# Selective scan: the copy of the first batch's sum one state sooner, and D*xc added in the middle of the sum over states

## What was changed

Two edits. ACT's copy of banks 6 and 7 moves from its iteration 18 to its iteration 17, so it stands between decay(17) and copy_c(17); its wait is the same. On PE the D*xc matmuls leave state 0: the one for the first half of the tokens is issued at state 7, that for the second half at state 9, each just ahead of that state's own sum and behind its wait for POOL's product. The identity matmul of state 0 now carries start=True. The number of instructions is the same.

```diff
@@ -43,6 +43,7 @@
 Y_GATED = NS + 6
+SKIP_AT = (7, 9)
@@ -552,15 +553,16 @@
                         if g:
                             pe.wait_ge(sem["y_copied"], at(pair, "y_copied", 1))
+                    if n in SKIP_AT:
                         pe.wait_ge(skip_ready, 1)
-                        for c in range(NC):
-                            mm(ps[:, 6 + c, :], skip[:, :], xc[:, g, c * CH:(c + 1) * CH], start=True, stop=False)
+                        c = SKIP_AT.index(n)
+                        mm(ps[:, 6 + c, :], skip[:, :], xc[:, g, c * CH:(c + 1) * CH], start=False, stop=False)
                     for c in range(NC):
...
                         m = mm(ps[:, 6 + c, :], ident, hc_slot(k)[:, c * CH:(c + 1) * CH],
-                               start=False, stop=(n == NS - 1))
+                               start=(n == 0), stop=(n == NS - 1))
@@ -903,7 +905,7 @@
-                    if k == NS + 2:
+                    if k == NS + 1:
 
                         act.wait_ge(sem["y_summed"], at(pair, "y_summed", NS))
                         act.activation(y_sum, banks(6), ACT.Copy).then_inc(sem["y_copied"], 1)
```

## What the kernel has to compute

```python
dA = jnp.exp(dt[..., None] * A)
dBu = dt[..., None] * Bm[:, :, None, :] * xc[..., None]
def step(h, inp):
    dA_t, dBu_t, C_t = inp
    h = dA_t * h + dBu_t
    y = jnp.einsum('ben,bn->be', h, C_t)
    return (h, y)
y = jnp.moveaxis(ys, 0, 1) + D_param * xc
y = y * silu(z)
```

## The kernel as it stood

| | |
|---|---|
| median of 3 runs | 1581.47 us (1581.17 to 1583.72) |
| the profiled execution: its own time | 1581.86 us |
| its span in the trace | 1580.1 us |
| mean granted clock of PE | 0.953 |
| the scan's 32 steps in the trace | pair 0: about 79 to 202 us; the next pairs some 389 us apart |

### One profiled run, no edit

The page is one execution under the profiler, slowest core; times in us unless marked ns, Lnnn a source line. Parts: engine busy times, 40 slices in busy tenths (PEclk is TensorE's granted clock), DMA queues, the critical chain, the costliest instruction groups (busy, mean ns, idle before and its releaser), DMA issues. The chain is left out here.

```text
span 1580.1 us, 16806 instructions
## 1 busy us (share of the span) xinstructions
PE 1388.4 (88%) x5782; PEld 572.7 (36%) x5802; DVE 1059.8 (67%) x1210; ACT 692.8 (44%) x983; POOL 425.8 (27%) x262
## 2 busy tenths in 40 slices
PE   6978889989978889999897888999989778899897
PEld 2222233346422223325632222332563322333265
DVE  3498955674559895567465987556736698756673
ACT  0465543244246554325416555432541655543344
POOL 3257710022006670002101766000300186500040
PEclk9989999998999999999898999999989899999998
DMA  8200020000000002000000000200000000020000
GB/s 251 75 0 1 0 60 8 1 0 1 14 0 0 1 1 68 1 0 1 1 14 0 0 1 1 67 1 1 2 1 14 0 1 0 4 51 0 1 2 14
DMA packets 24693, 26.03 MB, mean 16 GB/s; under 512 B 4610, under 2 KB 21794, under 8 KB 24098
## 3 DMA queue, kind: packets, MB, share of 16 engines
q1 hardware_dynamic: 24002, 20.61, 4.5%
q10 hardware_dynamic: 608, 4.34, 0.9%
HBM read 20.73 MB, written 4.21 MB: 16 GB/s over the span
## 5 line engine op out<-in xcount | busy, mean ns | idle before, releaser
L410 POOL TENSOR_TENSOR scratch<-scratch 128x1024 f32<-128x1024 f32 x124 | 296.1, 2388 | 460.4 <-DVE scratch L1092 241.5
L1092 DVE TENSOR_TENSOR_SCAN scratch<-ps,scratch 128x1024 f32<-128x1024 f32 x128 | 292.2, 2283 | 5.5 <-ACT ps L876 5.5
L562 PE MATMUL ps<-scratch,consts 128*128 128x512 f32 x512 | 248.8, 608 | 5.5 <-POOL scratch L410 3.3
L424 POOL TENSOR_TENSOR work<-work,rmax 128x512 f32<-128x512 f32 x64 | 67.4, 1053 | 618.2 <-DVE rmax L1218 618.2
L876 ACT ACTIVATE ps<-steps,vec 128x1024 f32<-128x1024 f32 x128 | 143.1, 1118 | 172.4 <-DVE scratch L1092 172.4
L1120 DVE TENSOR_TENSOR scratch<-scratch,ps 128x1024 f32<-128x1024 f32 x108 | 131.8, 1221 | 118.3 <-PE ps L621 114.4
L918 ACT ACTIVATE scratch<-ps 128x1024 f32<-128x1024 f32 x108 | 108.8, 1022 | 182.4 <-PE ps L608 182.4
L1084 DVE TENSOR_TENSOR scratch<-steps,ps 128x1024 f32<-128x1024 f32 x128 | 156.3, 1221 | 41.5 <-PE ps L533 30.6
L533 PE MATMUL ps<-bc,pick 128*128 128x512 bf16 x244 | 77.9, 398 | 83.1 <-DVE scratch L1084 82.7
L883 ACT ACTIVATE scratch<-ps 128x1024 f32<-128x1024 f32 x128 | 128.8, 1006 | 37.6 <-PE ps L544 37.6
L608 PE MATMUL ps<-h_odd,w 64*128 64x512 f32 x512 | 140.9, 636 | 3.8 <-ACT scratch L918 3.7
(11 more groups left out here) (195 smaller groups left out, 1666.2 us busy)
## 6 DMA issues: line engine op xcount, KB each, us to landing
steps<-routed_table SPq DMA_DIRECT2D x128, 64.5 KB, 1.9
decayT<-in_decayT SPq DMA_DIRECT2D x8, 512.0 KB, 17.2
work<-in_table ACTq DMA_DIRECT2D x1, 2064.0 KB, 13.6
routed_table<-work SPq DMA_DIRECT2D x1, 2064.0 KB, 6.4
w<-in_w ACTq DMA_DIRECT2D x4, 512.0 KB, 20.6
out<-h_even SPq DMA_DIRECT2D x4, 512.0 KB, 2.6
bc<-in_x_next SPq DMA_DIRECT2D x3, 512.0 KB, 3.5
bc<-in_x_first SPq DMA_DIRECT2D x1, 512.0 KB, 3.7
```

The lines of the kernel that those rows point to most:

```text
L410: pool.tensor_tensor(hc_slot(k), hs_slot(k), c_slot(k), ALU.mult).then_inc(sem["hc_ready"], 1)
L562: m = mm(ps[:, 6 + c, :], ident, hc_slot(k)[:, c * CH:(c + 1) * CH], start=False, stop=(n == NS - 1))
L1092: dve.tensor_tensor_scan(hs_slot(k), banks(DA_BANK), dbu_slot(k), 0.0, ALU.mult, ALU.add).then_inc(sem["scanned"], 1)
```

## A guess before measuring

DVE's idle time in the scan, waiting for PE's spread of B, was taken to bound the kernel. Gains of 21.5 + 3.6 = 25.1 us from 1581.47 us gave 1556.4 us, range 1553.8 to 1562 us.

## On the chip

The kernel now needs 1.7% less time.

The changed kernel takes 1556.12 us (median of 4 runs, 1554.24 to 1557.03); the kernel before takes 1582.60 us beside it (1581.17 to 1583.77). The ratio is 0.9832 with a 95% interval of 0.9815 to 0.9849, so it is faster by 26.5 us. The forecast was 1556.4 us, within 1553.8 to 1562.

What follows compares the result with a forecast made beforehand.

Steps and rivals of the forecast that it cites:

- What bounds the kernel: In the scan DVE's idle time is kernel time one for one; its drive waited 30.6 us for PE's spread of B.
- term of 25.1 us: Gain in the scan: 21.5 us from the earlier y copy plus 3.6 us from D*xc leaving state 0.
- Edit 1: ACT's y copy one iteration sooner, mid-scan; drive(20)'s waits of 4.66 to 5.66 us go, gaining 21.5 us.
- The slack at drive(20): Mid-scan, spread_b(20) would end at 150.9, DVE wanting it at 151.6: 0.7 us to spare.
- Edit 2a: D*xc leaves state 0, scan start; waits at drive(4) shrink, gaining 1.9 to 4.3 us, 3.6 taken.
- the upper bound: Scan start: all 4.3 us of waits at drive(4) saved if PE's clock rises when it did before.
- the worst case of the prediction: Scan start: late clock rise, sum and spread at low clock, spread_b(4) 0.6 us late per pair, 1.9 us gained.
- Edit 2b: D*xc joins states 7 and 9: about 0.9 us more PE work in four steps of a pair, no cost.
- The slack at step 23: At step 23, 1.15 us between spread_b(27) and DVE's use; 0.25 us stay after 0.9 us more PE work.
- the falling clock: PE's clock drops before sum_states(16); drive(20) late, 5 to 12 us given back, 1561 to 1568 us; chance 0.11.
- ACT as the late one: Mid-scan, ACT's moved copy delays decay(18) and scan(18); 2 us given back, 1558.5 to 1561 us; chance 0.08.
- the others: Another delay holds drive(20), within 3 us of now, chance 0.03; PE stays at low clock mid-scan, 1600 us, chance 0.02.

## Afterwards

### Why the prediction was right

- **What bounds the kernel**: right. DVE's waits in the scan were the kernel's time one for one. The term of 25.1 us for edits 1 and 2a met 24.95 us. One reading was wrong without effect: DVE does rest elsewhere in the scan, 1.19 us ahead of scan(31) in each pair. Each bracket overstates by 0.1 us, though: 21.49 + 4.35 us of waits went, but the ordinary distance of 0.1 us between a scan and the next drive stayed in their place, eight times.
- **Edit 1**: right, 21.5 us by brackets, and the order of events as forecast within 0.6 us, once the 0.5 us are taken off by which the changed kernel is ahead at this point. The slack at drive(20) was put at 0.7 us and is 1.3 us: I had let spread_c(18) start a little late and rounded each step up. For the same reason the cost of eight instructions ahead of spread_b(20) was put at 1.0 us and is 0.52 us.
- **Edit 2a**: the mechanism was right; that the size met the upper bound, and that the sum came out so closely, is in part luck. All waits at drive(4) went, 4.35 us where 3.6 were taken. In pair 1 sum_states(0) ran mostly at the low clock (3.14 us) and still no wait came, and in the changed kernel's last profile it was so in all four pairs (2.92 to 3.20 us). The rule of the Trainium skill, page "TensorE: Matmul & The Clock Gate", Part 1, that activity releases the clock, would have given 1.9 us by a later rise. The traces show late rises without a price and none that costs; the worst case of the prediction, the low clock through the whole sum and the spread behind it, came in no pair. But the prediction took the place of the rise from the kernel before as given. With the copy moved and D*xc left in front, the clock rose early enough in three pairs that 3.9 of the 4.35 us were gone already: of the 24.95 us the copy alone takes 22.9, where the prediction's terms give it 21.5 less four times 1.0, or 17.5 us. So D*xc at the front was worth 0.47 us in one kernel with the copy moved and 2.85 us in the other, and not 4.35 us.
- **Edit 2b**: right, no cost, by the run without D*xc. The slack at step 23, put at 0.25 us, is 0.3 us.
- **The rivals**: the falling clock didn't occur in the changed kernel, but the run with a second copy shows it at work behind a break of 1.91 us, in one pair of four, at 1.14 us. Breaks between 1.00 and 1.91 us at this place were not tried. ACT as the late one needed a second copy to cost 0.2 us. Nothing spoke for the others.
- **The median** fell by 1.4 us more than the sum, and yet the time met the forecast within 0.3 us, because the kernel before took 1582.60 us beside it and not the 1581.47 us from which the forecast was taken off. In the profiled pair 1.1 us are found outside the scans, spread over all stretches; what they come from isn't worked out, they are about the 1 us that the prediction allowed for the other stages.
- **The range**: the forecast's own range was given as 1554 to 1558.5 us. By its terms, 1.9 to 4.3 us for edit 2a and 1 us either way, it is 1554.7 to 1559.1 us. The measured time lies in both.

### What to carry to other kernels

A copy that an engine could have made one iteration sooner is worth what the next engine in line waits for it, and also the low clock that follows the wait: here 3.1 us of PE's idle time cost DVE 4.7 to 5.7 us. Work that must join a sum but needs no particular place in it belongs in the middle, where the engine is ahead of its reader, and spread over several steps; the slack of the tightest step, behind POOL's extra product, says how much fits. And read an idle time's cause as a queue: the last wait of a drive here was cured by moving an independent instruction into it.

### What the runs showed of the hardware that was not expected

- The same break of 1.91 us, in the same kernel, was followed by low clock in one pair and by high clock in three. Breaks of 3.0 and 3.1 us at the middle of the scan were followed by low clock within the next instructions in all 12 pairs (three profiles), one of 1.00 us in none of 36 (nine profiles).
- ACT's copies of 128x1024 start 0.90 us apart when they stand behind each other, though each row says 1.00 us. A slack on ACT read from row lengths is therefore too small by 0.1 us for each.
- A stage of PE with the same instructions took 132.4 or 134.1 us from the last scan to the attention (132.8 or 134.4 in pair 0), with the granted clock as the only difference seen. Over four pairs that is up to 6.7 us, more than several of the edits tested here were worth; the time from first to last scan, which repeats to 0.02 us in three profiles of the changed kernel and to 0.1 us in two of the kernel before, told them apart where medians couldn't.
